# Normalised rows written by ScalarE activations in place of VectorE operations, with GpSimd working out the bias

### Which function is being tuned?

```python
# 4 sequences of 512 rows of 128 features, a context of 77 rows each, 16 heads of 8
x = layer0_attention(x, ctx, mask)          # cross-attention; then, on out + residual:
#   (x - mu) / sqrt(var + 1e-05) * ln_g + ln_b
def _ln(x, g, b):
    m = jnp.mean(x, axis=-1, keepdims=True)
    v = jnp.var(x, axis=-1, keepdims=True)
    return (x - m) / jnp.sqrt(v + EPS) * g + b

h = _ln(x, ln1_g, ln1_b); x = x + self_attention(h)        # causal, rotary
h = _ln(x, ln2_g, ln2_b); x = x + cross_attention(h, ctx)  # rotary
h = _ln(x, ln3_g, ln3_b)
return x + (gelu(h @ fc1_w + fc1_b) @ fc2_w + fc2_b)
```

### What was edited?

Normalised rows are written as `Identity(scale * res + bias)` with the inverse deviation as scale and `-mean * rstd` as bias, each a column of a tile. The step `hat` is so done by ScalarE: 48 operations, four for each of the 12 items. `post_norm`, with the other 16 operations of L668, is not touched by the diff and stays on VectorE. GpSimd makes the bias behind the power, in two operations on 128x4, and signals when it stands; in layer 0 only with the second `stats`. The order of the steps is the same.

```diff
@@ -285,6 +285,7 @@
         mv = several(B, "mv", [P, T, 2])
         var = several(B, "var", [P, T])
         rstd = several(B, "rstd", [P, T])
+        offset = several(B, "offset", [P, T])
 
 
         q_flat = several(Q_RING, "q_flat", [P, H * S], BF16)
@@ -497,9 +498,14 @@
             pool.memset(e[P // 2:P], 0.0).then_inc(e_set, 1)
             pool.wait_ge(e_set, 1)
 
-            def inverse_deviation(b, n):
+            def inverse_deviation(b, n, with_offset):
                 pool.wait_ge(var_ready[b], n)
-                pool.tensor_tensor(rstd[b][:], var[b][:], minus_half[:], ALU.pow).then_inc(rstd_ready[b], 1)
+                power = pool.tensor_tensor(rstd[b][:], var[b][:], minus_half[:], ALU.pow)
+                if with_offset:
+                    settle(power)
+                    settle(pool.tensor_tensor(offset[b][:], mv[b][:, :, 0], rstd[b][:], ALU.mult))
+                    power = pool.tensor_scalar(offset[b][:], offset[b][:], -1.0, None, ALU.mult)
+                power.then_inc(rstd_ready[b], 1)
 
             def add_row(b, src, r):
 
@@ -531,7 +537,7 @@
                     pool.affine_select(out=both, in_=both, pattern=[[0, 2], [1, P]], compare_op=ALU.is_ge, fill=0.0,
                                        base=0, channel_multiplier=-1).then_inc(e_cut, 1)
                 if kind == "stats":
-                    inverse_deviation(b, a + 1 + k if a == LAYER0 else a + 2)
+                    inverse_deviation(b, a + 1 + k if a == LAYER0 else a + 2, a != LAYER0 or k == 1)
                 if kind == "hat":
 
                     add_row(b, res, NEXT_ROW[a])
@@ -612,6 +618,12 @@
                     act.activation(o_un[n % RING][:, k, :], ps_o[:, :], ACT.Copy).then_inc(o_copied, 1)
                 if kind == "turn_out":
                     act.activation(o_tr[b][:], src, ACT.Copy).then_inc(e_done, 1)
+                if kind == "hat":
+                    act.wait_ge(rstd_ready[b], a + 2)
+                    for t in range(T):
+                        ins = act.activation(hat[n % RING][:, t, :], res[b][:, t, :], ACT.Identity,
+                                             bias=offset[b][:, t:t + 1], scale=rstd[b][:, t:t + 1])
+                    ins.then_inc(hat_ready, 1)
                 if kind == "turn_hat":
                     g, bias = LN_GB[a]
                     act.activation(h_tr[b][:], src, ACT.Identity, bias=vec[:, bias:bias + 1], scale=vec[:, g:g + 1])\
@@ -764,8 +776,6 @@
                 if kind == "shift":
                     linked(dve.tensor_tensor(res[b][:], hat[n % RING][:], row[:, R_B0:R_B0 + 1, :].broadcast_to([P, T, D]),
                                              ALU.add))
-                if kind == "hat":
-                    normalised(n, a + 2).then_inc(hat_ready, 1)
                 if kind == "fc2":
                     dve.wait_ge(resb_ready[b], N_ATT + 1)
                     dve.tensor_tensor(y[b][:], src.rearrange("p (t d) -> p t d", t=T), resb[b][:], ALU.add).then_inc(v_out, 1)
```

### What did one profiled run look like?

How to read it: one execution, slowest core, us unless ns; L and a number is a source line. 1 busy time by engine, 2 the same in 40 slices (tenths; PEclk the granted TensorE clock), 3 DMA queues, 4 the chain that set the end, 5 groups by cost and what they waited for, 6 DMA issues and landing times.

```text
span 471.0 us, 7795 instructions
## 1 busy us (share of the span) xinstructions
PE 373.8 (79%) x2864; PEld 196.6 (42%) x2864; DVE 311.9 (66%) x682; ACT 271.4 (58%) x379; POOL 222.4 (47%) x252
## 2 busy tenths in 40 slices
PE   3167987585579387999779996999889868899886
PEld 1044453242234144444344453545533534545354
DVE  3176879769979997978627971897741749181540
ACT  6863643156134421676745666566787868677642
POOL 8232677339549952556444644362654646010110
PEclk9577998689579867999979999999999999999999
DMA  6367330013103030030042003120121223100001
GB/s 194 111 182 246 90 109 13 0 49 123 34 6 100 1 98 2 6 102 1 15 125 68 1 1 106 33 77 9 40 66 21 64 59 100 26 19 6 22 1 45
DMA packets 36737, 27.96 MB, mean 59 GB/s; under 512 B 12495, under 2 KB 35727, under 8 KB 36444
## 3 DMA queue, kind: packets, MB, share of 16 engines
q1 hardware_dynamic: 36700, 27.47, 19.4%
HBM read 5.53 MB, written 1.05 MB: 14 GB/s over the span
## 4 chain that ended last, share of the span: by engine, by line
PE 41%; DVE 23%; ACT 14%; POOL 6%; DMA 6%; SPq 5%; issue 5%; ACTq 0%; DVEq 0%; POOLq 0%
PE ps_o L901 10%; DVE hat L668 8%; PE ps_v L842 7%; DVE negm L727 7%; PE ps_e L868 5%; ACT e L608 5%; SPq L428 4%; DMA q_flat<-m_tr 3%; PE ps_v L934 3%; PE ps_e L796 2%; DMA k_flat<-k 2%; PE ps_e L926 2%; PE ps_v L848 2%; PE ps_e L877 2%; PE ps_v L915 2%
## 5 line engine op out<-in xcount | busy, mean ns | idle before, releaser
L608 ACT ACTIVATE e<-ps_e 77x1024 f32<-77x1024 f32 (+2 forms) x192 | 148.9, 807 | 95.9 <-PE ps_e L868 41.0
L727 DVE TENSOR_REDUCE negm<-ps_v 128x6 f32<-128x462 f32 (+5 forms) x272 | 153.4, 614 | 61.3 <-PE ps_v L842 35.0
L901 PE MATMUL ps_o<-e,v_st 128*32 128x512 f32 (+3 forms) x768 | 83.2, 508 | 5.2 <-POOL e L531 1.9
L524 POOL TENSOR_TENSOR e<-e,weight_t 77x1024 f32<-77x1024 f32 x26 | 61.9, 2400 | 31.0 <-ACT e L608 31.0
L842 PE MATMUL ps_v<-k_flat,q_flat 125*128 125x512 bf16 (+3 forms) x256 | 63.3, 318 | 13.9 <-DVE negm L727 9.2
L531 POOL TENSOR_SCALAR_AFFINE_SELECT e<-e 128x256 f32<-128x256 f32 x96 | 39.7, 415 | 56.4 <-ACT e L608 55.6
L868 PE MATMUL ps_e<-q_flat,k_flat 128*128 128x512 bf16 (+3 forms) x256 | 55.4, 306 | 4.0 <-DMA q_flat<-m_tr 2.4
L668 DVE TENSOR_SCALAR hat<-res,mv,rstd 128x128 f32<-128x128 f32 x64 | 54.3, 908 | 3.0 <-POOL rstd L502 3.0
L367 POOL TENSOR_TENSOR rot<-rot,tab 128x512 f32<-128x512 f32 (+1 forms) x28 | 27.6, 1007 | 52.6 <-ACT rot L571 52.6
L502 POOL TENSOR_TENSOR rstd<-var,minus_half 128x4 f32<-128x4 f32 x16 | 16.7, 1043 | 64.3 <-DVE var L662 64.1
L848 PE MATMUL ps_v<-causal,ident 128*128 128x128 bf16 (+2 forms) x176 | 45.0, 256 | 0.0
(11 more groups left out here) (114 smaller groups left out, 539.0 us busy)
## 6 DMA issues: line engine op xcount, KB each, us to landing
q_flat<-q SPq DMA_DIRECT2D x108, 128.0 KB
k_flat<-k SPq DMA_DIRECT2D x36, 128.0 KB
kc_flat<-kc SPq DMA_DIRECT2D x72, 19.2 KB
w<-in_weights SPq DMA_DIRECT2D x1, 1088.0 KB, 5.5
h_tr<-in_x_t SPq DMA_DIRECT2D x4, 256.0 KB, 3.2
resb<-in_x SPq DMA_DIRECT2D x4, 256.0 KB, 4.8
tab<-in_rope SPq DMA_DIRECT2D x1, 1024.0 KB, 8.8
out<-res SPq DMA_DIRECT2D x4, 256.0 KB, 2.3
```

Of the source, the lines that this page charges most:

```text
L524: pool.tensor_tensor(both, both, weight_t[:, :].unsqueeze(1).broadcast_to([SK, 2, S]), ALU.mult)\
L608: act.activation(e[0:keys, place % 2, 2 * u:2 * u + 2, 0:cols], ps_e[0:keys, E_AT[at] % E_RING, :, 0:cols], ACT.Exp).then_inc(e_done, 1)
L727: dve.tensor_reduce(negm[n % RING][:, t, h:h + heads], src[:, 0:heads * keys].rearrange("p (h k) -> p h k", h=heads), AX_X, ALU.max, negat ...
L901: ins = pe.matmul(ps_o[32 * j:32 * j + 32, S - cols:S], v_st[n % RING][:, at_v:at_v + 32], e[:, place % 2, j, 0:cols], start=first, stop=l ...
```

### How long did it take before?

| | |
|---|---|
| median of 3 runs | 474.67 us (474.31 to 478.04) |
| profiled execution | 472.73 us, span 471.0 us |
| busy share of the span | PE 79%, DVE 66%, ACT 58%, POOL 47% |
| chain that ended last | PE 41%, DVE 23%, ACT 14%, POOL 6%, DMA 6% |
| L668 in that chain | 8% of the span |
| operations of L668 | 64; 333 / 346 / 4819 ns (min, median, max) |
| 120 to 180 us, busy of 60 us | DVE 56.03, PE 41.96, POOL 40.82, ACT 19.54; granted clock 0.78 |
| 300 to 360 us, busy of 60 us | PE 55.91, ACT 43.80, DVE 38.78, POOL 31.47; granted clock 1.00 |
| ACT_TABLE_LOAD | 6, 1283 ns each |

### What happened to the run time?

Slower: a run takes 2.5% more time than it did.

The changed kernel takes 486.36 us (485.68 to 488.63, 4 runs) against 475.62 us (474.31 to 478.04) before: ratio 1.0251, 95% interval 1.0211 to 1.0292. It is slower by 2.5%. Its profiled execution took 485.68 us with a span of 484.0 us.

The account below looks back on a forecast made before the run. VectorE was taken as the bound from 120 to 180 us, 56.0 of 60 us busy. 474.67 less 9 won plus 3.5 lost gave about 469.2 us; predicted 469, range 460.5 to 478 eight times in ten.

Parts of the forecast that it names:

- Point 1: Layer 0: VectorE's row operations are held while GpSimd multiplies; four took 7.24 us, against 1.4 us by the median.
- Point 2: Three moved groups in or shortly before 120 to 180 us, on the chain: together 6 to 10 us saved, 9 taken.
- Point 3: Moved operations on ScalarE: 0.35 to 0.45 us each, 1.6 a group; GpSimd's bias and waits 0.8 us an item.
- Point 4: The other nine groups: 1.0 us more each where they are waited for, 3 to 4 us lost in all.
- Point 5: ScalarE, waiting for VectorE's statistics, holds exponentials: 18 us against 9 won, about 483 us; slower by over 1%: 0.23.

Follow-up runs that it names:

- the sixth: Kernel before with only the eight later items' normalised rows moved to ScalarE, layer 0 kept on VectorE; executions of 485.95, 494.28, 496.47 and 697.47 us.

### Why was the prediction wrong: the early gain came, the price in the later items was five times too small?

The main cause: moving the eight later items' row operations from VectorE to ScalarE puts them into the ordered stream that feeds TensorE with exponentials. Of the twelve items, numbered 0 to 11 with layer 0 as the first four, items 6 to 11 lost 18.0 us in the trace, by the starts of the same ScalarE operations in the two profiled executions; and with the move made in layer 0 alone the kernel took 468.72 us (474.1 for the kernel before beside it) where the whole change took 486.36 (475.62 beside it). The gain in layer 0 is real but a third of that loss: 5.4 us by time. Part of the 18.0 us is a lower TensorE clock behind the idle times that the move makes.

**Point 1, that VectorE's operations in layer 0 are held while GpSimd multiplies: right.** Before, single ones took up to 4819 ns with a median of 346. With GpSimd's multiplications cut to one column the longest took 1421 ns, beside a GpSimd addition on 128x512. On ScalarE all 48 took 477 to 495 ns, though GpSimd began a multiplication of 2.35 us in the midst of the third group. The Trainium skill's page "SBUF — State Buffer", section "SBUF: two separate sides", states that GpSimd's operations and some kinds of VectorE's share a pair of ports as an exclusive lock, held for a whole instruction, and that ScalarE never waits on anyone's port. The traces agree, with 4819 ns on the one engine and 495 at most on the other.

**Point 2, the gain of layer 0: right in kind, other in place, and smaller by time.** The prediction had 1.7, 2.5 and 2 to 5.6 us for three items, and took 9. The trace gave 4.3 and 6.2 us at the second and third, 10.5 in all, and nothing that lasted at the first: there the turned rows came 1.8 us sooner, but ScalarE, which stood 5.77 us waiting for the bias, began the exponential behind them 6.7 us later, and at its next copy the lead was gone. Measured alone, in a kernel with only layer 0 moved, 5.4 us were left (95% interval of the ratio 0.9852 to 0.9922); in its trace a stretch behind a transfer gave 3.3 us back, as it did in kernels that never had the lead.

**Point 3, the sizes of the new operations: right.** Four activations took 1.65 us (1.6 forecast). From the end of the power to the bias it took 0.60 us (0.8 forecast). The Trainium skill's page "ScalarE: Activation LUTs", section "What ACT_TABLE_LOAD costs", gives a fixed part, a part for each column and one for each pointer operand; for 128 columns and two pointers an estimate from it is 479 ns, and the trace agrees with a median of 481.

**Point 4, what the later groups cost: this is the step that failed.** The prediction charged them the difference between two engines, 1.6 + 0.8 - 1.4, about 1 us a group, and counted 3 to 4 us. The trace lost 18.0. The 1.4 was off as well: in the later items VectorE's groups had taken 1.1 to 2.9 us, and with that the forecast loss would have been smaller still. Three things were missed:

- *The whole duration counts, not the difference.* In those stretches VectorE had room (38.8 of 60 us busy from 300 to 360 us) and its groups hardly showed; only that of item 8 was on the chain. ScalarE's 1.65 us stood between two exponentials that TensorE was waiting for. Spare activations of the same size that nobody waits for, put there with the rows left on VectorE, made the kernel 6.9 us slower (481.01 against 474.1); their trace lost 2.3, 1.5, 2.2 and 1.4 us at items 6 to 9. Where the next exponential was not on the path the duration cost little: beside the stretch behind the transfer, the changed kernel lost 0.7 us at items 3 to 5.
- *Waiting in order holds back what doesn't need the bias.* With ScalarE only waiting for the bias at those places, and doing nothing there, the kernel was 7.4 us slower (481.95 against 474.55). The price fell at item 8 (3.9 us, of which 1.2 were lost there with only layer 0 moved, too) and at the end (1.3, nearly all of it VectorE's rows, which in that kernel waited 0.6 us longer as well). The trace so bears out 2.7 us for the order, not 7.4.
- *At the end both stand in series, and the clock falls.* The last two items lost 8.2 us, where spare work alone lost 0.2 and the wait alone 1.3. The clock fell before as well: at item 7, behind 2.43 us in which TensorE waited for an exponential, the granted clock was 0.50 from 380 to 385 us, and 1.4 of the 2.9 us were lost there. The kernel before kept 1.00 from 300 us on in its profiled execution.

The fall at item 7 stands in TensorE's timeline of the changed kernel (start us, us, engine, line; in square brackets the idle time ahead and what ended it):

```profile
377.09 0.63 PE L806 MATMUL ps_e<-ident,hat 128*128 128x128 f32 x4 [2.43 <-ACT e L614]
```

And in two of its windows of five us (busy us and count of PE, PEld, DVE, ACT and POOL, then the granted clock, the transfers' share and GB/s):

```profile
375.00:380.00 5.00, 2.34 (x14) 0.91 (x14) 0.19 (x1) 4.28 (x8) 1.45 (x2) 0.90 0.30 75
380.00:385.00 5.00, 3.87 (x22) 2.67 (x22) 1.46 (x7) 1.98 (x4) 0.00 (x0) 0.50 0.10 22
```

The tail can be followed in rows, too. ScalarE's and TensorE's operations in the tail of the changed kernel (timeline: start us, us, engine, line; in square brackets the idle time ahead and what ended it):

```profile
450.25 1.65 ACT L624 ACTIVATE hat<-res,offset,rstd 128x128 f32<-128x128 f32 x4 [0.95 <-POOL offset L507]
451.80 0.57 ACT L618 ACTIVATE o_un<-ps_o 128x512 f32<-128x512 f32 x1
...
462.06 1.65 ACT L624 ACTIVATE hat<-res,offset,rstd 128x128 f32<-128x128 f32 x4 [6.26 <-POOL offset L507]
463.73 1.28 ACT L637 ACT_TABLE_LOAD   x1
```

TensorE's timeline in the same kernel and stretch:

```profile
452.52 0.63 PE L806 MATMUL ps_v<-ident,o_un 128*128 128x128 f32 x4 [2.10 <-ACT o_un L618]
...
455.95 2.05 PE L925 MATMUL ps_v<-w,h_tr 128*128 128x128 f32 x8 [0.78 <-ACT h_tr L620]
457.79 5.15 PE L936 MATMUL ps_e<-h_tr,w 128*128 128x512 f32 x8
466.43 2.56 PE L944 MATMUL ps_v<-w,rot 128*128 128x128 f32 x16 [3.49 <-ACT rot L637]
```

And the timeline of TensorE in the kernel before, the two groups that answer to L925 and L936:

```profile
449.42 1.13 PE L915 MATMUL ps_v<-w,h_tr 128*128 128x128 f32 x8 [0.78 <-ACT h_tr L614]
450.39 3.60 PE L926 MATMUL ps_e<-h_tr,w 128*128 128x512 f32 x8
```

The copy of the last attention's output (L618) stands behind the rows of item 10, so TensorE is idle for 2.10 us. Then eight matmuls take 2.05 us instead of 1.13, and the next eight 5.15 instead of 3.60. The second of these is not on the chain, since it ends at 462.94 us and ScalarE is at item 11's rows until 463.71. The chain itself, in the changed kernel (start us, us, what):

```profile
450.25 1.65 ACT hat L624 x4
451.90 0.49 ACT o_un L618
...
454.06 1.13 PE ps_e L806 x4
...
455.95 2.06 PE ps_v L925 x8
...
462.46 1.25 ACT hat L624 x3
463.73 1.28 ACT L637
...
466.43 5.44 PE ps_v L944 x32
```

And in the kernel before, where the Gelu's table load (the 1.28 us of ScalarE) waits for no rows:

```profile
447.99 0.67 PE ps_e L796 x4
...
449.42 1.13 PE ps_v L915 x8
450.55 1.73 PE ps_e L926 x4
452.38 1.28 ACT L625
...
455.08 3.81 PE ps_v L934 x32
```

The 8.2 us are so 1.3 for the copy behind item 10's rows, 3.9 for the Gelu behind item 11's, and 3.0 for three groups of matmuls on the chain that ran slower (1.13 us instead of 0.67, 2.06 instead of 1.13, 5.44 instead of 3.81). The windows of five us of this stretch show why:

```profile
450.00:455.00 5.00, 2.42 (x16) 1.57 (x12) 0.78 (x2) 2.90 (x6) 1.44 (x2) 0.91 0.00 2
455.00:460.00 5.00, 4.22 (x12) 2.88 (x12) 1.90 (x10) 0.60 (x1) 0.00 (x0) 0.50 0.00 0
460.00:465.00 5.00, 2.94 (x6) 0.91 (x4) 0.28 (x3) 2.92 (x5) 2.70 (x4) 0.91 0.00 0
465.00:470.00 5.00, 3.57 (x22) 3.60 (x23) 0.00 (x0) 2.44 (x5) 0.00 (x0) 0.77 0.01 3
```

After TensorE was busy 2.42 of 5 us the granted clock is 0.50, its lower level of 1.2 GHz; the kernel before had 1.00 in the windows of the same work. The Trainium skill's page "TensorE: Matmul & The Clock Gate", Part 1, states that an idle TensorE is gated to half its clock; the trace agrees, with 0.50 behind these waits. The first four matmuls for item 10's Gelu end at 461.23 us, and the Gelu cannot begin until ScalarE, which waits 6.26 us for item 11's bias, has worked 1.65 us on its rows; TensorE waits 3.49 us for the first Gelu. With those rows moved behind the Gelu, this stretch lost 4.1 instead of 8.2 us in the trace, 1.6 of it because the clock did not fall a second time; then the Gelu waited for the slowed matmuls, the first four taking 3.17 us instead of 1.73. The kernel's time, 485.1 us, did not show the gain, since other stretches lost more.

**Point 5, the strongest way to the other side: right in kind, wrong in weight.** It named ScalarE, waiting for VectorE's statistics, holding back exponentials, 18 us against 9, which it put at about 483 us (474.67 - 9 + 18 is 483.7). That is nearly what happened (18.0 us against 10.5 in the trace; 486.36 us). That the two figures of 18 agree is in part luck: it came from twelve items at 1.5 us, where items 6 to 11 alone lost it, and the wait held exponentials at item 8 only; at items 6, 7 and 9 it was the rows' own duration, and 8.2 us came from the tail. It was given a chance of 0.23 for slower, though ScalarE was 73% busy from 300 to 360 us and its exponentials were on the chain there.

What stays open: the parts do not add up one by one. Spare work and wait alone lost 7.6 and 5.2 us from item 6 on, 12.8 together, the change 18.0. The rest I read as the two in series and the lower clock, of which 1.4 us at item 7 and 3.0 at the end are seen on rows, but no run changed the clock alone. Nor is a lower clock the change's alone: with only layer 0 moved it was 0.83 from 380 to 390 us. With only the later items moved, the times spread from 485.95 us upwards, and only the trace was used; there the clock stood at 1.00 behind the last Gelu wait, and the last two items lost 6.2 us instead of 8.2.

### To carry to other kernels

An operation that moves from an engine with room to one that feeds the critical engine can cost its whole duration there, not the difference between the two engines, and its wait also holds every operation behind it in the order. So ask first what stands behind the new place in that engine's stream, and whether the awaited value is there by then. Move only where the old engine is the bound: here the four items of layer 0 alone gave 468.72 us, while all twelve gave 486.36.

### What did the runs show of the hardware?

- GpSimd's wide operations cost VectorE time that the profile books as VectorE's own: with the multiplications of 77x1024 cut to one column, two groups of four row operations on VectorE fell from 5.27 and 7.24 us to 1.11.
- TensorE's lower clock turns a short gap into a longer one: behind a wait of 2.10 us the granted clock was 0.50, and eight matmuls on the chain took 2.06 us instead of 1.13; behind the next, of 3.49 us, it was 0.77, and 32 matmuls took 5.44 us instead of 3.81.
- After the longest transfer wait near 290 us the clock fell (to 0.66 from 283 to 293 us of the changed kernel), and not in the profiled execution of the kernel before. That stretch cost 2.4 to 3.4 us in the five kernels of the table in which the clock fell there, two of them with every row operation left on VectorE, and 0.2 us in the sixth, which kept 1.00. It says nothing about the change.
